# Two-layer cross-attention with MLP in split fp32: two weight loads, one transpose and two accumulator clears moved to later places

## The chip, the cores and the metric

The kernel runs on one core of one Trainium2 chip. The metric is device microseconds (us) of one execution. Beside the timed runs there is one profiled execution, from which all rows below are taken. Engines are PE (TensorE), ACT (ScalarE), DVE (VectorE), POOL (GpSimd) and SP (SyncE, which here only issues transfers); "SPq" in a row is a transfer that SP's queue issues.

## The reference

Shapes are batch 2, 256 query tokens and 512 context tokens, width 256, 16 heads of 128, MLP width 1024. Everything is fp32.

```
h = layer_norm(x);  x = x + cross_attention_1(h, ctx)
h = layer_norm(x);  x = x + cross_attention_2(h, ctx)
h = layer_norm(x);  x = x + gelu(h @ w_fc1 + b_fc1) @ w_fc2 + b_fc2

cross_attention(q_in, kv_in):
    q, k, v = q_in @ wq + bq, kv_in @ wk + bk, kv_in @ wv + bv      # per head
    k, v gain one learned row each (bias_k, bias_v)
    return (softmax(q k^T / sqrt(128)) v) @ wo + bo
```

## The kernel before

Every fp32 product is made of three TensorE passes over operands split into a rounded part (`_hi`) and the rest (`_lo`): hi x lo, lo x hi and hi x hi. The splits are made by ACT (rounding) and DVE or POOL (the rest).

**Stages.** A prologue, then layer 0, then layer 1, then the MLP. A layer has 16 heads in 8 pairs. Pairs are numbered through both layers: 0 to 7 and 8 to 15, and the work around one pair is a step. In each layer the first pair runs `first_step`, six pairs run `step` in a hardware loop (`Fori`), and the last runs `last_step`. A step handles four units u = 0 to 3 (two heads by two batches): scores, softmax, context (probabilities by values), output into the accumulators `acc`; meanwhile it projects queries, keys and values of the next pair.

**Turning the probabilities.** Context needs the probabilities transposed. DVE transposes 32x32 blocks of `probs` into `blocks` (L868), SP writes them to a scratch tensor in DRAM (`spill<-blocks`, L261, 512 KB each) and reads them back rearranged, four transfers of 128 KB for each unit (L271), into `wf2_hi` and `wf2_lo`, which serve as spare room until the MLP (rows show them as `wf_hi<-spill` and `wf_lo<-spill`). ACT rounds what landed into `pT_hi` (L601), DVE or POOL makes `pT_lo`, and PE's context reads both. SP may read a unit back only when its write has landed: `hold(spilled[u], ...)` stands ahead of the four reads.

**Order.** The order of every engine is written out by hand, and each engine runs its own list in that order with semaphore waits between engines. SP's list is one queue: weights and blocks go through it in the order of the code. In `step` SP issues the loads of `wk` (pair + 2) and `wo` (pair), writes units 0 and 1, reads them back, does the same for units 2 and 3, and issues the loads of `wq` and `wv` for later pairs. ACT's list has in `step`: `round_moved(pair, layer, 0)`, `round_moved(pair, layer, 1)`, then `round_o(pair - 1, 3)`, so the rounding of the last unit's context stands behind two roundings of landed blocks. PE's `step` ends with `project_k(3)`, a wait for `o_split` and `unit_output(3)`, the product by `wo` of that last unit.

**MLP weights.** `load_mlp(part)` brings 256 KB into one of two halves of `wf_raw` (L247); `split_mlp(part)` on POOL splits it. Parts 0 and 1 are loaded before step 0 and split by POOL in the prologue and the first step of layer 1. Parts 2 and 3 reuse the two halves; POOL splits them only after the last step of layer 1 (L352, L354). Parts 4 and 5 of the remaining four follow behind the last step.

**First step of layer 1.** PE computes four score tiles, clears both accumulators (`clear_acc`, L1267: zeros by zeros, start of the accumulation), computes the queries of batch 1, for which it waits for `h_split_late` (POOL, L409), and the third value tile `project_v(2)`, then the next scores, which wait for `q_split` (DVE, L838).

**MLP.** The hidden layer has 16 tiles n: 8 column tiles for batch 0, then 8 for batch 1. The h of batch 1 (for n from 8) is transposed from `z_sb` by four PE transposes (`transpose_z(LAYERS, 1, "mlp")`, L1273) between tiles of batch 0. ACT applies gelu (L811), DVE splits each result in program order (L1172, L1174), with the scaling of batch 1's h (L962) ahead of its tile 2 and the split of that h (L971) ahead of its tile 3. Output products run six tiles behind (`mlp_output(n - 6, t)`); the last six tiles' outputs run behind all hidden tiles, first t = 1 into `ps_ctx`, then t = 0 into `acc`.

Of the kernel before, what the change touches and what calls it, by code (L numbers as in the profile page):

```python
# [12 lines left out]
BATCH, QLEN, CLEN, D = 2, 256, 512, 256  # L13
# [57 lines left out]
def build_program(nc, spill, x_in, ctx_in, wq_in, wk_in, wv_in, wo_in, vrows_in, head_rows_in,  # L71
                  dim_rows_in, out_rows_in, wf1_in, wf2_in, out):
    with ExitStack() as stack:
# [131 lines left out]
        def _(sp):  # L205
            def load_wk(n):
                sp.dma_start(wk_raw[:].rearrange("p c n -> p (c n)"), wk_in[:, bass.ds(n * DC * PW, DC * PW)]).then_inc(wk_loaded, LOAD)

            def load_wq(n):
                sp.dma_start(wq_raw[:].rearrange("p c n -> p (c n)"), wq_in[:, bass.ds(n * DC * PW, DC * PW)]).then_inc(wq_loaded, LOAD)  # L210
# [5 lines left out]
            def load_wo(n):  # L216
                sp.dma_start(wo_raw[:].rearrange("p h n -> p (h n)"), wo_in[:, bass.ds(n * 2 * D, 2 * D)]).then_inc(wo_loaded, LOAD)
# [20 lines left out]
            def load_mlp(part):  # L238
                if part < WF1_PARTS:
                    src = wf1_in[:, 2 * PW * part:2 * PW * (part + 1)].rearrange("p (c n) -> p c n", c=DC)  # L240
                    dst = wf_raw[:, part % 2, :].rearrange("p (c n) -> p c n", c=DC)
                else:
                    src = wf2_in[:, 2 * D * (part - WF1_PARTS):2 * D * (part - WF1_PARTS + 1)].rearrange("p (f n) -> p f n", n=D)
                    dst = wf_raw[:, part % 2, :].rearrange("p (f n) -> p f n", n=D)
                if part >= 2:
                    sp.wait_ge(wf_split, part - 1)
                sp.dma_start(dst, src).then_inc(wf_loaded[part % 2], LOAD)  # L247
# [7 lines left out]
            def write_blocks(pair, layer, u, first):  # L255

                done = pair - layer
                if not first or layer > 0:
                    hold(landed[u], QB * LOAD * done)
                hold(blocks_ready, NU * done + u + 1)  # L260
                sp.dma_start(spill[u].rearrange("p g r -> p (g r)"),  # L261
                             blocks[:, u % 2, :, :, :, :].rearrange("p g c q b -> p (g c q b)")).then_inc(spilled[u], LOAD)
# [11 lines left out]
            def step(pair, layer, first=False, wq=True, wv=True):  # L274
                if first:

                    if layer > 0:
                        sp.wait_ge(blocks_ready, NU * (pair - layer))
                        sp.wait_ge(landed[0], QB * LOAD * (pair - layer))
                    sp.sem_inc(blocks_ready, 1)  # L280
                    sp.sem_inc(landed[0], QB * LOAD)
                    sp.sem_inc(spilled[0], LOAD)
                sp.wait_ge(wk_split, pair + 2)
                load_wk(pair + 2)
                if first:
                    sp.wait_ge(wq_split, pair + 2)
                    load_wq(pair + 2)
                else:
                    sp.wait_ge(wo_split, pair)
                    load_wo(pair)  # L290
                for half in range(2):
                    units = [u for u in (2 * half, 2 * half + 1) if u > 0 or not first]
                    for u in units:
                        write_blocks(pair, layer, u, first)
                        if first:
                            read_blocks(pair, layer, u, first)
                    if not first:
                        for u in units:
                            read_blocks(pair, layer, u, first)
                if wq:  # L300
                    sp.wait_ge(wq_split, pair + 3)
                    load_wq(pair + 3)
                if wv:
                    sp.wait_ge(wv_split, pair + 2)
                    load_wv(pair + 2)

            def last_step(pair, final=False):
                if not final:
                    sp.wait_ge(wk_split, pair + 2)
                    load_wk(pair + 2)  # L310
                sp.wait_ge(wo_split, pair)
                load_wo(pair)
                if not final:
                    sp.wait_ge(wo_split, pair + 1)
                    load_wo(pair + 1)
                    sp.wait_ge(wv_split, pair + 2)
                    load_wv(pair + 2)
# [5 lines left out]
                step(pair, 0)  # L323
            last_step(PAIRS - 1)
            step(PAIRS, 1, first=True)
            for part in range(2, 4):
                load_mlp(part)
            with sp.Fori(PAIRS + 1, ALL_PAIRS - 2) as pair:
                step(pair, 1)
            step(ALL_PAIRS - 2, 1, wq=False, wv=False)  # L330
            last_step(ALL_PAIRS - 1, final=True)
            for part in range(4, WF1_PARTS + FT // 2):
                load_mlp(part)
# [850 lines left out]
        def _(pe):  # L1184
# [26 lines left out]
            def project_v(m, where):  # L1211

                for i in range(2):
                    toks = slice((2 * m + i) * P, (2 * m + i + 1) * P)
                    last = product(ring[V_BANKS[where][m]][:, i * PW:(i + 1) * PW],
                                   [(cT_hi[:, c, toks], cT_lo[:, c, toks], wv_hi[:, c, :], wv_lo[:, c, :]) for c in range(DC)])
                last.then_inc(v_filled, 1)
# [45 lines left out]
            def clear_acc(n, b):  # L1263

                if n > 0:
                    pe.wait_ge(x_ready, BATCH * (n - 1) + b + 1)
                pe.matmul(acc[b][:], zeros[:, 0:P], zeros[:], start=True, stop=False)  # L1267
# [64 lines left out]
            def first_step(pair, layer):  # L1332
                pe.wait_ge(k_split, NK * pair + 1)
                pe.wait_ge(q_split, NQ * (pair + layer) + 1)
                pe.wait_ge(v_summed, NV * pair + 1)
                scores(0, 0, "first")
                scores(0, 1, "first")
                pe.wait_ge(q_split, NQ * (pair + layer + 1))
                pe.wait_ge(v_summed, NV * pair + 2)
                scores(1, 0, "first")  # L1340
                pe.wait_ge(k_split, NK * (pair + 1))
                scores(1, 1, "first")
                if layer > 0:
                    for b in range(BATCH):
                        clear_acc(layer, b)
                pe.wait_ge(h_split_late, layer + 1)
                project_first_q(0, 1, layer)
                project_first_q(1, 1, layer)
                pe.wait_ge(exp_done, NS * pair + 1)
                project_v(2, "first")  # L1350
                pe.wait_ge(q_split, NQ * (pair + layer + 1) + 1)
                scores(2, 0, "first")
                pe.wait_ge(exp_done, NS * pair + 3)
                scores(2, 1, "first")
                pe.wait_ge(q_split, NQ * (pair + layer + 2))
                scores(3, 0, "first")
                pe.wait_ge(v_summed, NV * pair + 3)
                scores(3, 1, "first")
                pe.wait_ge(p_ready_pool, NORMS_POOL * pair + 1)
                transpose_first(0, layer)  # L1360
                pe.wait_ge(p_ready_pool, NORMS_POOL * pair + 2)
                pe.wait_ge(exp_done, NS * pair + 4)
                transpose_first(1, layer)
                pe.wait_ge(wq_split, pair + 2)
                pe.wait_ge(exp_done, NS * pair + 5)
                project_q(0, "first")
                pe.wait_ge(exp_done, NS * pair + 6)
                project_v(3, "first")
                pe.wait_ge(exp_done, NS * pair + 7)
                project_k(0, "first")  # L1370
                pe.wait_ge(exp_done, NS * (pair + 1))
                project_q(1, "first")
                pe.wait_ge(first_split, layer + 1)
                project_k(1, "first")
                pe.wait_ge(pT_split[0], pair - layer + 1)
                project_k(2, "first")
                pe.wait_ge(q_split, NQ * (pair + layer + 3))
                project_k(3, "first")
# [232 lines left out]
            keep_warm(KEEP_WARM)  # L1611
            hidden_first()
            for n in range(2, NG):
                if n == 5:
                    transpose_z(LAYERS, 1, "mlp")
                if n == FT:
                    pe.wait_ge(h_split, LAYERS + 2)
                hidden_layer(n)
                if n >= G_LAG:
                    for t in range(QTB):  # L1620
                        mlp_output(n - G_LAG, t)
# [53 lines left out]
```

## Time and profile before

| what | value |
|---|---|
| time, median of 3 runs | 498.99 us (498.9, 498.99, 500.34) |
| span of the profiled execution | 497.4 us |
| median less span | 1.6 us |
| PE busy | 489.4 us, 98% |
| POOL, DVE, ACT busy | 414.2, 391.4, 331.2 us |
| DMA queue of SP | 82.28 MB |

The profiled execution's own time is recorded as its span, from the first to the last instruction; the three timed runs are other executions. PE's ends are modelled: two matmuls of 256 columns start 0.12 us apart while each is shown with 0.28 us, so a busy PE can hide a gap of up to some 0.16 us, and longer gaps are read from starts.

### The profile page before, as it was taken

Reading aid. Unit: us, or ns where it says so; the run is one execution under the profiler, and the core shown is the slowest. Engines: PE = TensorE matmul, PEld = TensorE weight load, DVE = VectorE, ACT = ScalarE, POOL = GpSimd, SP = SyncE. Lnnn points to the kernel's source line nnn. Section 1 sums busy time; section 2 is a strip of 40 time slices with the busy share of each in tenths; the row PEclk is TensorE's granted clock in tenths of the full one; section 3 lists DMA queues with packets and bytes.
Section 4 is the critical chain, followed back from the end, with each engine's and each line's share of the span. In section 5 each row is a group of like instructions: output and inputs, shape, how many; then the busy total and the mean of one; then the engine's idle time right before and its main releaser. Section 6 shows DMA issues by size and latency. Waiting matters only on the chain.

```text
span 497.4 us, 11021 instructions
## 1 busy us (share of the span) xinstructions
PE 489.4 (98%) x3228; PEld 444.8 (89%) x3228; DVE 391.4 (79%) x911; ACT 331.2 (67%) x727; POOL 414.2 (83%) x387
## 2 busy tenths in 40 slices
PE   8999999999999999999999989999999999999997
PEld 6888998998999898999988879989989989999997
DVE  4889878888878878856789868788878888766896
ACT  3677867667776867665486866758676677768541
POOL 4877989989898998996597969989989898999542
DMA  8435886756667676612115776675866566640001
GB/s 278 141 97 174 273 240 204 199 189 194 183 205 196 208 214 190 192 43 65 42 43 194 239 255 169 209 223 179 235 190 193 193 195 186 198 120 1 23 23 42
DMA packets 52901, 82.56 MB, mean 166 GB/s; under 512 B 5882, under 2 KB 33934, under 8 KB 52878
## 3 DMA queue, kind: packets, MB, share of 16 engines
q1 hardware_dynamic: 52878, 82.28, 54.1%
q8 instruction: 11, 0.18, 0.2%
q14 instruction: 12, 0.10, 0.1%
HBM read 53.42 MB, written 28.84 MB: 165 GB/s over the span
## 4 chain that ended last, share of the span: by engine, by line
PE 85%; POOL 4%; issue 3%; DVE 3%; DMA 3%; ACT 1%; SPq 1%; POOLq 0%; ACTq 0%; DVEq 0%
PE ring L1190 62%; PE ps_ctx L1190 10%; PE acc L1190 10%; DMA spill<-blocks 1%; PE ring L1236 1%; POOL probs L422 1%; DMA wf_hi<-spill 1%; DMA probs<-ctx_in 1%; SPq L271 1%; POOL v_lo L415 1%; POOL wf_lo L354 1%; DVE pT_lo L890 0%; PE ring L1545 0%; DVE h_lo L971 0%; PE ring L1273 0%
## 5 line engine op out<-in xcount | busy, mean ns | idle before, releaser
L905 DVE TENSOR_REDUCE row_max<-ring 128x1 f32<-128x512 f32 x112 | 76.1, 688 | 27.4 <-PE ring L1190 27.2
L634 ACT ACTIVATE probs<-ring,shift 128x512 f32<-128x512 f32 x112 | 76.5, 684 | 18.8 <-DVE shift L910 18.6
L415 POOL TENSOR_TENSOR v_lo<-v_sum,v_hi 128x512 fp32r<-128x512 f32 x64 | 83.0, 1299 | 2.7 <-ACT v_hi L584 2.7
L868 DVE STREAM_TRANSPOSE blocks<-probs 128x512 f32<-128x512 f32 x108 | 70.1, 687 | 5.5 <-POOL probs L422 5.2
L422 POOL TENSOR_SCALAR probs<-probs,inv 128x512 f32<-128x512 f32 x80 | 55.6, 702 | 19.8 <-DVE inv L918 19.7
L427 POOL TENSOR_TENSOR pT_lo<-wf_lo,pT_hi 128x1024 fp32r<-128x1024 f32 x28 | 67.1, 2419 | 0.0
L1190 PE MATMUL ring<-pT_lo,v_hi 128*128 128x256 f32 x208 | 58.4, 281 | 0.2 <-DVE pT_lo L890 0.2
L566 ACT ACTIVATE k_hi<-ring,cols 128x512 fp32r<-128x512 f32 x57 | 37.8, 689 | 30.7 <-PE ring L1190 30.6
L1190 PE MATMUL ring<-pT_hi,v_hi 128*128 128x256 f32 x208 | 58.0, 279 | 0.0
L1190 PE MATMUL ring<-pT_hi,v_lo 128*128 128x256 f32 x208 | 58.0, 279 | 0.0
L1190 PE MATMUL ring<-wv_lo,cT_hi 128*128 128x256 f32 x196 | 54.9, 280 | 0.0
L1190 PE MATMUL ring<-wv_hi,cT_lo 128*128 128x256 f32 x196 | 54.7, 279 | 0.0
L1190 PE MATMUL ring<-wv_hi,cT_hi 128*128 128x256 f32 x196 | 54.7, 279 | 0.0
L591 ACT ACTIVATE probs<-probs,inv 128x512 f32<-128x512 f32 x48 | 33.4, 726 | 21.8 <-DVE inv L918 21.8
L1190 PE MATMUL ring<-cT_lo,wk_hi 128*128 128x512 f32 x118 | 46.6, 395 | 0.0
L1190 PE MATMUL ring<-cT_hi,wk_hi 128*128 128x512 f32 x118 | 46.4, 393 | 0.0
L1190 PE MATMUL ring<-cT_hi,wk_lo 128*128 128x512 f32 x118 | 46.3, 393 | 0.0
L1190 PE MATMUL ring<-k_lo,q_hi 128*128 128x512 f32 x112 | 44.2, 395 | 0.2
L1190 PE MATMUL ring<-k_hi,q_lo 128*128 128x512 f32 x112 | 44.0, 393 | 0.0
L1190 PE MATMUL ring<-k_hi,q_hi 128*128 128x512 f32 x112 | 43.9, 392 | 0.0
L427 POOL TENSOR_TENSOR pT_lo<-wf_hi,pT_hi 128x1024 fp32r<-128x1024 f32 x14 | 33.8, 2411 | 11.4 <-ACT pT_hi L601 11.4
L584 ACT ACTIVATE v_hi<-v_sum 128x512 fp32r<-128x512 f32 x64 | 40.4, 631 | 3.9 <-DVE v_sum L847 2.3
(208 smaller groups left out, 1640.7 us busy)
## 6 DMA issues: line engine op xcount, KB each, us to landing
spill<-blocks SPq DMA_DIRECT2D x54, 512.0 KB, 2.9
wf_lo<-spill SPq DMA_DIRECT2D x112, 128.0 KB, 3.2
wf_hi<-spill SPq DMA_DIRECT2D x104, 128.0 KB, 3.1
wk_raw<-wk_in SPq DMA_DIRECT2D x17, 256.0 KB, 2.8
wq_raw<-wq_in SPq DMA_DIRECT2D x17, 256.0 KB, 3.6
wv_raw<-wv_in SPq DMA_DIRECT2D x16, 256.0 KB, 3.8
vrows<-vrows_in SPq DMA_DIRECT2D x16, 256.0 KB, 4.1
wo_raw<-wo_in SPq DMA_DIRECT2D x16, 256.0 KB, 2.7
```

The costliest lines, as they stand in the source:

```text
L271: sp.dma_start(moved_to(u)[BLK * g:BLK * (g + 1), :, :], spill[u].rearrange("(i a) g r -> a i g r", a=BLK)[:, :, g, :]).then_inc(landed[u] ...
L354: pool.tensor_tensor(lo, raw, hi.bitcast(F32), ALU.subtract).then_inc(done, 1)
L415: pool.tensor_tensor(v_lo[:, 2 * m:2 * m + 2, :], v_sum[:, m % 2, :].rearrange("p (t c) -> p t c", c=PW), v_hi[:, 2 * m:2 * m + 2, :].bitc ...
L422: pool.tensor_scalar(probs[:, u, q, :], probs[:, u, q, :], inv[:, u, q:q + 1], 0.0, ALU.mult, ALU.add).then_inc(p_ready_pool, 1)
L427: pool.tensor_tensor(pT_lo[:, u % 2, :, :].rearrange("p c (i q) -> p c i q", i=QB), moved(u), pT_hi[:, u % 2, :, :].bitcast(F32).rearrange ...
L566: act.activation(k_hi[:, h, b * CLEN:(b + 1) * CLEN], ring[K_BANKS[where][j]][:], ACT.Identity, bias=column(BK, pair, h, where)).then_inc( ...
L584: act.activation(v_hi[:, 2 * m:2 * m + 2, :], v_sum[:, m % 2, :].rearrange("p (t c) -> p t c", c=PW), ACT.Copy).then_inc(v_rounded, 1)
L591: act.activation(probs[:, u, q, :], probs[:, u, q, :], ACT.Copy, scale=inv[:, u, q:q + 1]).then_inc(p_ready_act, 1)
L634: act.activation(probs[:, u, q, :], ring[S_BANKS[where][QTB * u + q]][:], ACT.Exp, bias=shift[:, u, q:q + 1], scale=SCALE, accum_out=row_s ...
L868: last = dve.transpose(blocks[:, u % 2, :, :, q, :].rearrange("p g c b -> p c g b"), probs[:, u, q, :].rearrange("p (c g b) -> p c g b", g ...
L905: dve.reduce_max(row_max[:, u, q:q + 1], ring[S_BANKS[where][QTB * u + q]][:], AX_X).then_inc(max_done, 1)
L1190: ins = pe.matmul(out_ap, a, b, start=start and i == 0, stop=stop and i == len(passes) - 1)
```

## The change

Three pieces of code are put in later places; nothing is added or removed.

```diff
@@ sync @@
             step(PAIRS, 1, first=True)
-            for part in range(2, 4):
-                load_mlp(part)
             with sp.Fori(PAIRS + 1, ALL_PAIRS - 2) as pair:
                 step(pair, 1)
             step(ALL_PAIRS - 2, 1, wq=False, wv=False)
+            for part in range(2, 4):
+                load_mlp(part)
             last_step(ALL_PAIRS - 1, final=True)
@@ tensor, first_step @@
                 scores(1, 1, "first")
-                if layer > 0:
-                    for b in range(BATCH):
-                        clear_acc(layer, b)
                 pe.wait_ge(h_split_late, layer + 1)
                 project_first_q(0, 1, layer)
                 project_first_q(1, 1, layer)
                 pe.wait_ge(exp_done, NS * pair + 1)
                 project_v(2, "first")
+                if layer > 0:
+                    for b in range(BATCH):
+                        clear_acc(layer, b)
                 pe.wait_ge(q_split, NQ * (pair + layer + 1) + 1)
@@ tensor, MLP @@
             for n in range(2, NG):
-                if n == 5:
+                if n == 6:
                     transpose_z(LAYERS, 1, "mlp")
```

On SP, at the end of step 8 (the first of layer 1), where the hardware loop over steps 9 to 13 begins. The row `wf_raw<-wf_in` is the pair of MLP loads.

```order
 L213 DMA wv_raw<-wv_in 128x512
 L214 DMA vrows<-vrows_in 128x512
-L247 DMA wf_raw<-wf_in 128x512 x2
-L328 UNCONDITIONAL_BRANCH
-L328 ISA
+L326 UNCONDITIONAL_BRANCH
+L326 ISA
 L207 ISA
 L207 DMA wk_raw<-wk_in 128x512
```

The two MLP loads no longer stand between the loads of `wv` and `wk`; the branch rows differ in their line number only.

On SP, from step 14 into the last step.

```order
 L261 DMA spill<-blocks 128x1024 x2
 L271 DMA wf_lo<-spill 32x4x256 x8
+L247 DMA wf_raw<-wf_in 128x512 x2
 L217 DMA wo_raw<-wo_in 128x512
 L247 DMA wf_raw<-wf_in 128x512 x2
```

The loads now stand behind the last eight reads of blocks and ahead of the last load of `wo`.

On PE, in the MLP: `ring1` holds hidden tile 4, `ring2` tile 5, `ring3` tile 6.

```order
 L1190 MATMUL ring1<-h_hi,wf1_hi 128x256
-L1273 MATMUL ps_ctx<-ident,z_sb 128x128 x4
 L1190 MATMUL ring2<-h_lo,wf1_hi 128x256
...
 L1190 MATMUL ring2<-h_hi,wf1_hi 128x256
+L1273 MATMUL ps_ctx<-ident,z_sb 128x128 x4
 L1190 MATMUL ring3<-h_lo,wf1_hi 128x256
```

The four transposes stand behind the six matmuls of tile 5 and no longer ahead of them. The orders of DVE, ACT and POOL do not change.

## Rows read from the trace of the kernel before

**Rows 1.** The page: span, and busy time by engine.

```profile
span 497.4 us, 11021 instructions
...
PE 489.4 (98%) x3228; PEld 444.8 (89%) x3228; DVE 391.4 (79%) x911; ACT 331.2 (67%) x727; POOL 414.2 (83%) x387
```

**Rows 2.** Waits of PE over the span: us in total, times, longest us.

```profile
PE acc L1190 <- DVE o_lo L898: 1.4, 1, 1.4
```

**Rows 3.** Timeline of PE at the end of step 9: start, us, instruction [idle before].

```profile
294.90 0.40 PE L1190 MATMUL ring<-cT_hi,wk_hi 128*128 128x512 f32 x1
296.74 0.39 PE L1190 MATMUL acc<-wo_lo,o_hi 128*128 128x256 f32 x1 [1.44 <-DVE o_lo L898]
```

**Rows 4.** Timeline of ACT and DVE at the same place.

```profile
292.46 1.06 ACT L601 ACTIVATE pT_hi<-wf_hi 128x1024 fp32r<-128x1024 f32 x1 [3.43 <-DMA wf_hi<-spill]
...
294.74 1.06 ACT L601 ACTIVATE pT_hi<-wf_hi 128x1024 fp32r<-128x1024 f32 x1 [1.22 <-DMA wf_hi<-spill]
...
296.20 0.48 DVE L898 SCALAR_TENSOR_TENSOR o_lo<-ps_ctx,cols,o_hi 128x256 fp32r<-128x256 f32 x1 [3.72 <-ACT o_hi L624]
```

**Rows 5.** Timeline of SP's queue in step 9, issues only.

```profile
278.33 0.91 SPq L247 DMA_DIRECT2D wf_raw<-wf_in  x2
...
280.84 2.17 SPq L261 DMA_DIRECT2D spill<-blocks  x2
288.02 3.66 SPq L271 DMA_DIRECT2D wf_hi<-spill  x8
```

**Rows 6.** Timeline of SP's queue in step 1, the same place of layer 0.

```profile
52.22 2.17 SPq L261 DMA_DIRECT2D spill<-blocks  x2
57.01 3.92 SPq L271 DMA_DIRECT2D wf_hi<-spill  x8
```

**Rows 7.** Timeline of ACT and DVE in step 1.

```profile
61.30 1.06 ACT L601 ACTIVATE pT_hi<-wf_hi 128x1024 fp32r<-128x1024 f32 x1 [0.86 <-DMA wf_hi<-spill]
...
65.07 0.48 DVE L898 SCALAR_TENSOR_TENSOR o_lo<-ps_ctx,cols,o_hi 128x256 fp32r<-128x256 f32 x1 [1.24 <-ACT o_hi L624]
```

**Rows 8.** Timeline of PE: the first matmuls of steps 1, 7, 9 and 15.

```profile
42.20 0.39 PE L1190 MATMUL ring<-k_lo,q_hi 128*128 128x512 f32 x1
...
207.04 0.39 PE L1190 MATMUL ring<-k_lo,q_hi 128*128 128x512 f32 x1
...
270.80 0.39 PE L1190 MATMUL ring<-k_lo,q_hi 128*128 128x512 f32 x1
...
437.59 0.39 PE L1190 MATMUL ring<-k_lo,q_hi 128*128 128x512 f32 x1
```

**Rows 9.** Timeline from step 14 into the MLP: SP's queue, ACT, POOL.

```profile
434.00 5.47 SPq L271 DMA_DIRECT2D wf_lo<-spill  x8
...
446.03 1.04 ACT L601 ACTIVATE pT_hi<-wf_lo 128x1024 fp32r<-128x1024 f32 x1
...
468.41 0.62 POOL L352 TENSOR_SCALAR wf_hi<-wf_raw 128x512 fp32r<-128x512 f32 x1 [0.93 <-DVE z_sb L951]
```

**Rows 10.** Timeline of POOL, PE and PE's weight loads in the first step of layer 1.

```profile
249.86 1.44 POOL L409 TENSOR_TENSOR h_lo<-h_full,h_hi 128x256 fp32r<-128x256 f32 x2 [0.47 <-ACT h_hi L642]
...
251.16 0.62 PE L1267 MATMUL acc<-zeros 128*128 128x512 f32 x2
251.61 0.28 PE L1190 MATMUL ring<-h_lo,wq_hi 128*128 128x256 f32 x1
...
254.64 0.19 PEld L1190 LDWEIGHTS ring<-k_lo,q_hi 128*128 128x128 f32 x1 [0.28 <-DVE q_lo L838]
```

**Rows 11.** Timeline of PE and DVE in the MLP.

```profile
474.86 0.76 PE L1273 MATMUL ps_ctx<-ident,z_sb 128*128 128x128 f32 x4 [0.88 <-DVE z_sb L951]
...
477.27 0.75 DVE L971 TENSOR_TENSOR h_lo<-h_full,h_hi 128x256 fp32r<-128x256 f32 x2
...
491.58 0.43 DVE L1174 TENSOR_TENSOR v_lo<-v_sum,v_hi 128x256 fp32r<-128x256 f32 x1
...
492.10 0.34 PE L1190 MATMUL ps_ctx<-wf_lo,v_hi 128*128 128x256 f32 x1
```

**Rows 12.** The chain of waits in the MLP: start, us, what.

```profile
477.76 0.71 PE ring L1190 x6
```

## The prediction

> **What bounds the kernel now.** I read the page first: PE is busy for 489.4 of 497.4 us [rows 1]. The end can only come earlier where PE stands still, or where it does work that could be left out, and this change leaves none out. So next I read the waits of PE. The longest single wait is 1.4 us, for `o_lo` [rows 2]; it happens once. The timeline places it at the end of step 9, the second step of layer 1: the last matmul of `project_k(3)` starts at 294.90, and the first of `unit_output(3)` at 296.74 [rows 3]. No other PE wait falls between the first step of layer 1 and the end of the last one but small ones in the last step. The other two places that the change touches are a short wait of 0.28 us in the first step of layer 1 [rows 10] and one of 0.88 us in the MLP [rows 11].
>
> **Why step 9 waits.** Going back from the wait: `o_lo` was made at 296.20, because DVE had idled 3.72 us for ACT, and ACT had idled 3.43 us, until 292.46, for blocks read back from DRAM [rows 4]. `round_moved` for units 0 and 1 stands ahead of `round_o(pair - 1, 3)` in ACT's list, so late blocks hold back PE's last output of the pair before. SP issued the reads of unit 0 at 288.02, though the write that they wait for had been issued at 280.84 [rows 5], 7.18 us before. At 278.33, just ahead of that write, SP had issued the two MLP loads, 512 KB [rows 5].
>
> Layer 0 shows the same step without these loads. Its step 1 starts at 42.20, step 9 at 270.80 [rows 8]: 228.60 apart. The writes, at 52.22 and 280.84, are 228.62 apart; the reads, at 57.01 and 288.02, are 231.01 apart [rows 5, 6]. From write to reads it is 4.79 us in step 1 and 7.18 us in step 9. So 2.39 us are added behind the write, with the same wk, wo, wq and wv loads around it in both. ACT begins with the blocks at 61.30 in step 1 and 292.46 in step 9 (231.16 apart), `o_lo` begins at 65.07 and 296.20 (231.13 apart) [rows 4, 7].
>
> **The change part by part.**
>
> *The two loads leave step 9.* Their removal should turn step 9 into the image of step 1. `o_lo` would end at 65.07 + 0.48 + 228.60 = 294.15 [rows 7, 8], before PE even starts its last key matmul at 294.90 [rows 3], so PE doesn't wait and 0.75 us of slack is left. What it is worth I read from PE's own offset between the layers: 228.60 at steps 1 and 9, and 437.59 - 207.04 = 230.55 at steps 15 and 7 [rows 8]. Between them layer 1 loses 1.95 us against layer 0, the wait of 1.44 us and the part of the gap that modelled ends hide; the offset also shows that the loss is never caught up. Bounds: nothing, if the 2.39 us have another cause, and 1.95 us, since step 1 has no wait left to give. I take 1.95, as the twin step has the same code, the same neighbours in SP's queue and the same times to some hundredths up to the write. SP also saves the 0.91 us in which it issued the two loads [rows 5], ahead of wk and wo; step 1 has the same order without them, so this is in the 1.95 already.
>
> *The loads enter between step 14 and the last step.* They come behind the eight reads that SP issues from 434.00 to 439.47 [rows 9]. Both their waits, for POOL's splits of parts 0 and 1, were met in the first step of layer 1, so SP stops for nothing. Behind them on SP are the last load of wo, which has to wait for POOL anyway, and the loads of parts 4 and 5. What they can hold up are the blocks of unit 3, whose reads are the last issued. In step 9 the last read was issued by 288.02 + 3.66 = 291.68 [rows 5], and ACT began with its blocks at 294.74, after idling for them [rows 4]: 3.06 us. So unit 3 lands near 439.47 + 3.06 = 442.5, and ACT takes it at 446.03 [rows 9], with no wait: 3.5 us of cover. A delay as large as the whole 2.39 us would still be hidden. The cost is nothing, and the cover to watch is that 3.5 us. POOL splits part 2 at 468.41 [rows 9], nearly 28 us behind the load's new place.
> The Trainium skill, in "DMA: Bandwidth & Descriptors", section "Rules for kernel authors", advises to issue a transfer early and wait for it late. By that rule this move is a step back, and the sum would be no gain at step 9 or a new wait for `wf_raw` at the MLP. The rows here speak for the opposite at this place, since the early transfer took the queue from a later one that was needed sooner.
>
> *The clears move behind the third value tile.* Before, two clears run from 251.16, and the queries start at 251.61: 0.45 us [rows 10]. The queries also need `h_split_late`, met at 249.86 + 1.44 = 251.30 [rows 10]. Without the clears they start at 251.34, 0.27 us earlier, and PE idles 0.18 us instead of clearing. From there to the next scores it was 254.64 - 251.61 = 3.03 us, of which the last 0.28 us were a wait for `q_lo` [rows 10], a chain that hangs on the queries themselves and so also moves by 0.27. PE's own work ends near 251.34 + 2.75 + 0.45 = 254.54, the chain at 251.34 + 3.03 = 254.37; the scores start at the later, up to 0.1 us before the old 254.64. I take 0.05. Bounds: 0.27 gained if the clears were free, 0.18 lost if the new idle time adds and the old one stays.
>
> *The transposes move behind hidden tile 5.* PE idles 0.88 us until 474.86 for `z_sb`; a hidden tile is 0.71 us [rows 11, 12]. Tile 5 fits into the gap: from 473.98 to 474.69, and the transposes start at 474.86 as before. The h of batch 1 is not later. Its split ends at 477.27 + 0.75 = 478.02 [rows 11], and hidden tile 8, which needs it, comes up at 474.86 + 0.76 + 4 x 0.71 = 478.46. So PE runs 0.71 us ahead of before. But DVE doesn't: its order and its starting point (`z_sb`, then the transposes) are unchanged, and in the 28 rows from 477.27 to 491.58 none shows idle time. It hands over the last tile at 491.58 + 0.43 = 492.01, and the matmul that needs it started at 492.10 [rows 11], only 0.09 us later. PE will wait there some 0.6 us instead. What gets through is 0.05 us; the bounds are 0 and 0.71. What is late next is DVE's splitting of the gelu results.
>
> **Sum.** 1.95 + 0.05 + 0.05 = 2.05 us off a span of 497.4, which gives 495.3. The median of the runs stands 1.6 us above the span, and I carry that over: 498.99 - 2.05 = 496.9, said as 497.0, 0.4% faster. A measurement of this kernel can tell about 0.3% from no change, 1.5 us, so the forecast lies not far outside it.
>
> **The rivals.**
>
> *The gap in step 9 stays, in whole or in part.* The queue there also carries wq, wv, wk and wo, and the two writes of 512 KB. If these fill it whether or not the MLP loads are ahead, the reads come late again. For it: the wait named in the chain is for the write's landing, not for an MLP load. Against it: step 1 has all the same transfers and no wait. Time: 498.99 - 0.1 = 498.9 if all of it stays, 497.9 with half of it. 0.16.
>
> *The new place costs more than the old one (slower).* If the two loads share the transfer engines with the reads of step 14 rather than follow them, unit 3 of pair 14 lands late, ACT's `round_moved(pair - 1, 3)` holds up what is behind it, and PE's `context(3)` waits in the last step. It decides from a delay of 3.5 us on, more than the 2.39 us that the loads cost in step 9. Were it twice that, 4.78 us, PE would lose 1.3 us: with the step 9 gap still there 500.3, without it 498.2. Against it: the reads are issued ahead, the cover is larger than any delay the trace shows, and neither ACT nor PE waits in the last step for anything transferred. 0.04.
>
> *The tail gives its 0.71 us too.* If DVE gets through its list sooner because PE hands tiles over earlier, the whole of the filled gap counts: 496.3. For it: PE's gap is real. Against it: DVE shows no idle time to give back. 0.05.
>
> **How the numbers follow.** The forecast has 0.75. With the third rival 0.80 lies over 0.3% faster; no change has 0.17, nearly all from the first rival and a little from the second; slower by over 0.3% has 0.03, as even the second rival's price has to come out above 1.5 us. The range goes from 496.3, the tail's gain or some scatter, to 498.7, which takes in most of the cases where part of the step 9 gap stays.
>
> **What would show it.** In the profile after: PE's wait list has no wait for `o_lo` of 1 us or more; SP issues the reads of step 9 near 285.6 and ACT has blocks near 289.9; PE's starts of step 9 and step 15 are 1.95 us closer to each other than 166.79 us [rows 8]. In the last step neither ACT nor PE waits for a transfer. In the first step of layer 1 the wait for `q_lo` is gone and one for `h_lo` of under 0.2 us appears. In the MLP the wait at the transposes shrinks from 0.88 to about 0.2 us, and one of about 0.6 us appears at the first matmul of the last tile's output into `ps_ctx`. The prediction is wrong if the reads of step 9 still come 7 us behind the write, or if time is lost after 439.

## The result and the profile after

| | before | changed |
|---|---|---|
| median of 19 runs each | 499.21 us (497.86 to 501.95) | 497.59 us (496.78 to 499.44) |
| ratio, with its 95% interval | | 0.9968 [0.9958, 0.9978] |
| span of the profiled execution | 497.4 us | 495.0 us |
| own time of that execution | | 496.78 us |
| PE busy | 489.4 us | 489.1 us |

The changed kernel is 1.6 us faster, by the interval between 1.1 and 2.1 us. The two profiled executions differ by 2.4 us. The profiled one of the changed kernel was its fastest of 19, so the stage numbers matter more than its total.

The page of the changed kernel, as in [rows 1]:

```profile
span 495.0 us, 11021 instructions
PE 489.1 (99%) x3228; PEld 444.5 (90%) x3228; DVE 391.2 (79%) x911; ACT 331.0 (67%) x727; POOL 413.7 (84%) x387
```

All waits of PE in the changed kernel (us in total, times, longest us), where [rows 2] stood before:

```profile
PE ring L1261 <- POOL zeros L430: 1.3, 1, 1.3
PE ring L1190 <- DVE h_lo L971: 0.7, 1, 0.7
PE ps_ctx L1190 <- DVE v_lo L1174: 0.5, 1, 0.5
PE ring L1545 <- DMA probs<-ctx_in: 0.3, 1, 0.3
PE ps_ctx L1273 <- DVE z_sb L951: 0.2, 1, 0.2
PE ring L1190 <- DVE pT_lo L890: 0.2, 1, 0.2
```

There is no wait for `o_lo` any more. The waits for `zeros`, `ctx_in` and `h_lo` lie in the prologue. The one for `v_lo` is the new wait at the last MLP tile, and the one for `z_sb` what is left at the transposes.

**Step 9.** The timeline of SP's queue in the changed kernel, against [rows 5]:

```profile
278.14 0.34 SPq L207 DMA_DIRECT2D wk_raw<-wk_in  x1
278.68 0.34 SPq L217 DMA_DIRECT2D wo_raw<-wo_in  x1
280.44 2.17 SPq L261 DMA_DIRECT2D spill<-blocks  x2
284.99 3.66 SPq L271 DMA_DIRECT2D wf_hi<-spill  x8
```

The reads come 284.99 - 280.44 = 4.55 us behind the write, where it was 7.18. The write itself took 4.5 us from its issue to its landing, and 7.1 before, so in both kernels the reads leave as soon as it has landed. ACT, DVE and PE follow, against [rows 3, 4]:

```profile
289.28 1.06 ACT L601 ACTIVATE pT_hi<-wf_hi 128x1024 fp32r<-128x1024 f32 x1 [0.61 <-DMA wf_hi<-spill]
...
293.04 0.48 DVE L898 SCALAR_TENSOR_TENSOR o_lo<-ps_ctx,cols,o_hi 128x256 fp32r<-128x256 f32 x1 [0.98 <-ACT o_hi L624]
...
294.54 0.39 PE L1190 MATMUL ring<-cT_hi,wk_hi 128*128 128x512 f32 x1
294.77 0.28 PE L1190 MATMUL acc<-wo_lo,o_hi 128*128 128x256 f32 x1
```

`o_lo` ends at 293.52, 1.25 us before PE's last key matmul hands over at 294.77, and PE goes from one to the other without a gap (0.23 us is the usual distance of such matmuls).

**The new place of the loads.** SP's queue from step 14 into the last step:

```profile
431.69 5.23 SPq L271 DMA_DIRECT2D wf_lo<-spill  x8
436.96 0.91 SPq L247 DMA_DIRECT2D wf_raw<-wf_in  x2
```

In the last step ACT idles only for PE and DVE, never for a transfer.

**First step of layer 1.** PE, and its weight loads, against [rows 10]:

```profile
250.58 0.39 PE L1190 MATMUL ps_ctx<-k_hi,q_hi 128*128 128x512 f32 x1
251.00 0.39 PE L1190 MATMUL ring<-h_lo,wq_hi 128*128 128x256 f32 x1
...
253.81 0.31 PEld L1267 LDWEIGHTS acc<-zeros 128*128 128x128 f32 x2
254.17 0.19 PEld L1190 LDWEIGHTS ring<-k_lo,q_hi 128*128 128x128 f32 x1
```

PE now idles 0.19 us (251.00 - 250.58 - 0.23) ahead of the queries. The wait for `q_lo` is gone.

**MLP.** PE at the transposes and at the last tile, and DVE behind POOL's residuals, against [rows 11]:

```profile
472.55 0.76 PE L1273 MATMUL ps_ctx<-ident,z_sb 128*128 128x128 f32 x4 [0.18 <-DVE z_sb L951]
...
489.75 0.39 PE L1190 MATMUL ps_ctx<-wf_lo,v_hi 128*128 128x256 f32 x1 [0.52 <-DVE v_lo L1174]
```

```profile
484.58 3.24 POOL L402 TENSOR_TENSOR x_res<-x_sb,out_rows 128x256 f32<-128x256 f32 x4 [4.68 <-DVE v_lo L1174]
```

```profile
484.41 0.29 DVE L1172 CAST v_hi<-v_sum 128x256 fp32r<-128x256 f32 x1
484.74 0.86 DVE L1174 TENSOR_TENSOR v_lo<-v_sum,v_hi 128x256 fp32r<-128x256 f32 x1
485.52 0.83 DVE L1172 CAST v_hi<-v_sum 128x256 fp32r<-128x256 f32 x1
486.38 0.84 DVE L1174 TENSOR_TENSOR v_lo<-v_sum,v_hi 128x256 fp32r<-128x256 f32 x1
487.15 0.82 DVE L1172 CAST v_hi<-v_sum 128x256 fp32r<-128x256 f32 x1
488.01 0.43 DVE L1174 TENSOR_TENSOR v_lo<-v_sum,v_hi 128x256 fp32r<-128x256 f32 x1
```

**Where the 2.4 us of the span came from**, by PE's starts of the same matmul before and after: 1.95 from step 9 on; about 0.35 ahead of layer 1, which is 0.54 in the prologue less the 0.17 that step 1 took longer; 0.01 in the first step of layer 1; 0.07 in the MLP. The change touches nothing ahead of layer 1, so that part is scatter between executions. Of the rest, the 1.95 is the change's; 0.08 is too little to tell from scatter, as the table below shows for the MLP.

### The profile page after: what moved, and what is told of

Its sections match the earlier page's. It is cut to its first block, busy times and chain, and to the rows that moved or that the text cites. A ratio compares the mean times of both kernels' runs of the same rounds, so it can differ in the third digit from the quotient of the medians.

```text
span 495.0 us, 11021 instructions
## 1 busy us (share of the span) xinstructions
PE 489.1 (99%) x3228; PEld 444.5 (90%) x3228; DVE 391.2 (79%) x911; ACT 331.0 (67%) x727; POOL 413.7 (84%) x387
## 2 busy tenths in 40 slices
DMA packets 52901, 82.56 MB, mean 167 GB/s; under 512 B 5882, under 2 KB 33934, under 8 KB 52878
## 4 chain that ended last, share of the span: by engine, by line
PE 91%; DVE 6%; DMA 1%; POOL 1%; ACT 1%; issue 0%; DVEq 0%; POOLq 0%
PE ring L1190 68%; PE ps_ctx L1190 11%; PE acc L1190 9%; PE ring L1236 1%; DVE v_lo L1174 1%; DVE k_hi L1172 1%; DVE k_lo L1174 1%; DMA probs<-ctx_in 1%; DVE v_hi L1172 1%; DVE h_lo L971 0%; DVE pT_lo L890 0%; PE ring L1545 0%; DVE z_sb L951 0%; PE ring L1273 0%; DVE k_lo L825 0%
## 5 line engine op out<-in xcount | busy, mean ns | idle before, releaser
L825 DVE SCALAR_TENSOR_TENSOR k_lo<-ring,cols,k_hi 128x512 fp32r<-128x512 f32 x57 | 41.3, 745 | 2.1 <-ACT k_hi L566 0.4
```

What stands on the lines that cost most here:

```text
L825: dve.scalar_tensor_tensor(out=k_lo[:, h, part], in0=ring[K_BANKS[where][j]][:], scalar=column(BK, pair, h, where), in1=k_hi[:, h, part].b ...
```

## The experiments

The stages below are distances between the same instruction in two steps, read from each kernel's timelines of PE and SP: PE from step 9 to step 10 and from step 1 to step 2, SP's write to its reads in steps 9 and 1, and PE from the first transposes of the MLP, those of batch 0, to its last matmul. All in us.

| kernel | PE 9→10 | write→reads, step 9 | PE 1→2 | write→reads, step 1 | MLP |
|---|---|---|---|---|---|
| before | 26.83 | 7.18 | 25.04 | 4.79 | 26.47 |
| changed | 25.03 | 4.55 | 25.21 | 5.60 | 26.40 |
| e1_loads_only | 25.04 | 4.15 | 26.27 | 6.57 | 26.36 |
| e2_loads_back | 27.27 | 6.86 | 25.03 | 4.85 | 26.42 |
| e4_tiny_loads | 25.03 | 4.80 | 25.86 | 5.98 | 26.45 |
| e3_one_load | 26.23 | 6.16 | 25.63 | 6.07 | 26.40 |
| e5_four_loads | 27.38 | 5.91 | 25.75 | 6.19 | 26.46 |
| e7_two_loads_step1 | 25.03 | 5.03 | 26.54 | 6.56 | 26.39 |
| e8_changed_again | 25.05 | 5.65 | 26.39 | 6.57 | 26.39 |
| e6_z_at_7 | 25.04 | 4.56 | 25.09 | 5.56 | 27.27 |
| x1_residual_early | 25.04 | 5.57 | 25.29 | 5.78 | 25.95 |
| x2_weights_behind_reads | 25.03 | 2.91 | 25.27 | 3.29 | 26.47 |
| x3_both | 25.03 | 2.85 | 25.58 | 3.38 | 25.97 |

From step 9 to 10 PE wins 26.83 - 25.03 = 1.80 us at once, and 1.95 by step 15 (166.08 to 164.13 us from step 9 to the same late matmul of PE in step 15).

The MLP column says how far the third piece can be read: with the transposes at their old place it is 26.47 (before) and 26.36 (e1), at the new one and with the rest of the MLP unchanged 26.39 to 26.47.

### Only the loads moved: e1_loads_only

The kernel before with the first piece of the diff alone.

> The kernel before with the two MLP loads alone moved behind step 14; clears and transposes stay. Theory (the 512 KB ahead of the writes of step 9 delay them, and that is the gain): PE's wait for o_lo at the end of step 9 is gone, steps 9 and 15 start 164.8 us apart, and nearly all of the gain is here: 1.95 us, ratio 0.996 to 0.997. The waits of 0.28 us for q_lo and 0.88 us for z_sb stay as before. Rival (the gain comes from clears and transposes, or from all three together): under 0.5 us faster, ratio 0.999 or more.

Measured: 497.28 us (496.25 to 499.4, 12 runs), ratio 0.9969 [0.9951, 0.9987] against 498.94 of the kernel before, timed beside it. That is the whole of the change's 0.9968. Step 9 lost its wait, and the one at the transposes stayed, at 0.89 us. Its profiled execution had something new, though, at the end of step 1, on PE:

```profile
66.12 0.40 PE L1190 MATMUL ring<-cT_hi,wk_hi 128*128 128x512 f32 x1
66.92 0.38 PE L1190 MATMUL acc<-wo_lo,o_hi 128*128 128x256 f32 x1 [0.40 <-DVE o_lo L898]
```

No instruction up to there differs from the kernel before. Step 1 is not always the free twin that it was in the profile of before. Of the 1.24 us that it took beyond the shortest one (25.03, e2), some 0.7 lie at this wait (a gap of 0.57 by starts, and 0.1 in the matmuls right behind it). The other 0.5 lie much earlier, 5.9 us into the step; e8 below takes that up.

### The loads put back: e2_loads_back

```diff
             step(PAIRS, 1, first=True)
+            for part in range(2, 4):
+                load_mlp(part)
             with sp.Fori(PAIRS + 1, ALL_PAIRS - 2) as pair:
                 step(pair, 1)
             step(ALL_PAIRS - 2, 1, wq=False, wv=False)
-            for part in range(2, 4):
-                load_mlp(part)
```

This leaves the clears and the transposes as the change has them.

> The changed kernel with the two MLP loads put back behind step 8. Theory: PE waits 1.4 us for o_lo at the end of step 9 again, the reads of step 9 come about 7.2 us behind the write, and what clears and transposes bring together is 0.1 us: ratio 0.9998, no difference that can be timed. Rival (the filled gap of 0.71 us in the MLP reaches the end): 0.7 to 0.8 us faster, ratio 0.9985.

Measured: 499.55 us (498.51 to 501.1, 12 runs), ratio 1.0008 [0.9989, 1.0026]: the other two pieces alone give nothing that can be told. The wait is back, 1.90 us by PE's timeline, and so are the reads at 6.86 us behind the write:

```profile
294.22 0.40 PE L1190 MATMUL ring<-cT_hi,wk_hi 128*128 128x512 f32 x1
296.52 0.39 PE L1190 MATMUL acc<-wo_lo,o_hi 128*128 128x256 f32 x1 [1.90 <-DVE o_lo L898]
```

With e1 this settles which piece carries the gain. It does not say yet what of the loads costs it: SP's time to issue them, or their bytes.

### Issue time or bytes: e4_tiny_loads

The changed kernel with two extra loads of 4 KB each at the old place, into a buffer of their own that nobody reads.

```diff
             step(PAIRS, 1, first=True)
+            for i in range(2):
+                sp.dma_start(extra[:, i, :], wf1_in[:, 8 * (i % 2):8 * (i % 2 + 1)]).then_inc(extra_loaded, LOAD)
             with sp.Fori(PAIRS + 1, ALL_PAIRS - 2) as pair:
```

> The changed kernel with two extra loads at the old place behind step 8, of 8 columns each (4 KB in place of 256 KB) into a small buffer that nothing reads. SP spends the same two issues there, the queue carries almost no bytes. Theory (bytes in the queue delay the write): no PE wait for o_lo, the reads of step 9 come 4.5 to 4.8 us behind the write. Rival (it is SP's 0.9 us of issuing, or two more entries in the queue): the reads come 5.4 us or more behind the write, or the wk load starts 0.9 us later and with it part of the wait comes back.

Measured: 497.89 us in a single execution, span 496.1. SP's queue in step 9:

```profile
278.82 0.91 SPq L329 DMA_DIRECT2D extra<-wf_in  x2
...
281.41 2.17 SPq L263 DMA_DIRECT2D spill<-blocks  x2
286.21 3.66 SPq L273 DMA_DIRECT2D wf_hi<-spill  x8
```

SP spends the same 0.91 us on issuing, the reads come 4.80 us behind the write, and PE has no gap (25.03). The two small loads also make as many packets as two of 256 KB: the profile counts 53189 packets here and in e7 below, 52901 in the changed kernel. So it is the bytes. The Trainium skill, in "DMA: Bandwidth & Descriptors", section "Queues, rings and completion order", says that each transfer engine takes up descriptors in the order of its ring; e4 against e2 agrees in so far as what lies ahead of the write delays it, and two large loads do so where two tiny ones do not.

### Fewer and more bytes: e3_one_load, e5_four_loads

e3 puts `load_mlp(2)` at the old place and leaves `load_mlp(3)` at the new one. e5 is the changed kernel with four extra loads of 256 KB at the old place, again into a buffer of their own.

> The changed kernel with one of the two MLP loads (part 2, 256 KB) at the old place behind step 8, the other behind step 14. Theory (the delay is in proportion to the bytes ahead of the write): from write to reads about 5.8 us, 1.2 us more than without and 1.2 us less than with both; slack of 1.2 us eats most of it, so PE's gap at the end of step 9 is 0 to 0.3 us, not half of 1.6. Rival (any load there costs the whole): the gap is 1 us or more.

> The changed kernel with four extra loads of 256 KB (1 MB) at the old place, into a buffer of their own that nothing reads: twice the bytes of the kernel before. Theory: from write to reads about 9.4 us, 2.4 us more than with two loads, and since the slack is used up by then all of that reaches PE: the wait at the end of step 9 grows from 1.4 to about 3.8 us. Rival (the wait is set by something other than the queue): it stays near 1.4 us.

Measured, e3: 498.55 us in a single execution (498.11 for the kernel before beside it), span 496.7. The reads are 6.16 us behind the write, where 5.8 was expected: half the bytes brought 1.6 of the 2.6 us of delay, in one execution each. PE lost 1.20 us from step 9 to 10, but only 0.5 of it is the gap for `o_lo`, where in the kernel before all 1.80 stood at that gap. Another gap, of 0.48 us by starts, stood ahead of 283.68, for ACT's `probs`. ACT was late there because it had waited for blocks of the step before:

```profile
281.23 1.06 ACT L601 ACTIVATE pT_hi<-wf_lo 128x1024 fp32r<-128x1024 f32 x1 [1.73 <-DMA wf_lo<-spill]
```

SP took 3.00 us to issue those four reads, from 274.89 on, where it takes 1.73 in the changed kernel, and it issued them ahead of the MLP load (279.36). So this gap is not the load's. In e2 they took 2.85 us. Why they are slow in some executions is open.

Measured, e5: 501.58 us in a single execution, span 499.8. PE's gap at `o_lo` was 297.60 - 295.22 - 0.23 = 2.15 us, not the 3.8 expected. SP's queue tells why:

```profile
278.48 1.86 SPq L329 DMA_DIRECT2D extra<-wf_in  x4
...
281.23 1.45 SPq L219 DMA_DIRECT2D wo_raw<-wo_in  x1
283.04 0.91 SPq L263 DMA_DIRECT2D spill<-blocks  x2
288.95 3.66 SPq L273 DMA_DIRECT2D wf_hi<-spill  x8
```

SP was held 1.45 us at a load of `wo` that is issued in 0.34 elsewhere, and the write itself went out late, at 283.04. Counted from PE's start of step 9, the reads are issued 17.83 us in, against 17.22 (before) and 17.88 (e2) with 512 KB. But e2 issued its loads 8.43 us in, late by the slow reads just named, while e5 issued its own 7.36 us in and the kernel before 7.53. So the time from the first load's issue to the reads compares better: 7.39 us with the tiny loads (e4), 8.19 with 256 KB (e3), 9.69 and 9.45 with 512 KB (before, e2), 10.47 with 1 MB. These are single executions, but more bytes made the reads later each time; the first 512 KB added about 2.2 us and the second about 0.9. The delay is not proportional to the bytes, and that part of e5's expectation is refuted. e5 also lost more further on: from step 9 to the matmul of step 15 it took 168.13 us, 4.00 more than the changed kernel, of which 2.35 fall before step 10. The last section takes up the other 1.65.

### The same bytes in the other layer: e7_two_loads_step1

The changed kernel with two extra loads of 256 KB behind step 0, into a buffer of their own.

```diff
             step(0, 0, first=True)
+            for i in range(2):
+                sp.dma_start(extra[:, i, :], wf1_in[:, 512 * (i % 2):512 * (i % 2 + 1)]).then_inc(extra_loaded, LOAD)
             with sp.Fori(1, PAIRS - 1) as pair:
```

> The changed kernel with two extra loads of 256 KB into a buffer that nothing reads, at the end of step 0, so that they stand in layer 0 where the two MLP loads stood in layer 1. Theory (the place in the queue makes the wait, nothing particular to layer 1): PE waits for o_lo at the end of step 1, 1.2 us or more, and step 2 starts 26.8 us or more behind step 1 instead of 25.0 to 25.3; step 9 is free of a wait. Rival (layer 1 is different): step 1 stays under 26 us.

Measured: 498.9 us in a single execution, span 497.1. PE at the end of step 1:

```profile
66.40 0.40 PE L1195 MATMUL ring<-cT_hi,wk_hi 128*128 128x512 f32 x1
67.91 0.38 PE L1195 MATMUL acc<-wo_lo,o_hi 128*128 128x256 f32 x1 [1.12 <-DVE o_lo L903]
```

The wait moved to layer 0 and step 9 stayed free (25.03). The cause travels with the bytes. The step took 26.54 us, under the 26.8 expected, and the next kernel shows that step 1 can wait without these loads too.

### How steady the twin is: e8_changed_again

The changed kernel, unaltered, timed beside the last variants.

> The changed kernel itself, as the measure for the two versions beside it. Steps 9 to 15 take 164.1 us with no wait at the end of step 9. Step 1, whose writes stand behind five loads in both kernels, takes 25.0 to 26.3 us, as in the profiles so far. Ratio to before 0.996 to 0.998.

Measured: 498.02 us (496.71 to 499.62, 12 runs), ratio 0.9971 [0.9957, 0.9985]. The profiled execution was the slowest of the 12, at 499.62. In it PE waited at the end of step 1, with not one extra byte:

```profile
67.50 0.40 PE L1190 MATMUL ring<-cT_hi,wk_hi 128*128 128x512 f32 x1
68.53 0.38 PE L1190 MATMUL acc<-wo_lo,o_hi 128*128 128x256 f32 x1 [0.63 <-DVE o_lo L898]
```

Step 1 took 26.39 us, and the reads came 6.57 us behind the write. The code up to the end of step 1 is the same in ten of the thirteen kernels of the table (all but e7 and the two that move weights there, x2 and x3), and there PE's step 1 ranges from 25.03 to 26.39 us, write to reads from 4.79 to 6.57. The whole step mixes two waits, though. By starts, the gap for `o_lo` is 0.80 us here and 0.57 in e1, the two longest without extra loads, and 1.28 in e7. So step 1 sits at the edge of the same stall, and e7's loads brought 0.5 us more of it than any execution without them. The other wait stands 5.6 to 6 us into the step. There PE waits for ACT's `probs`, and ACT, up to 0.84 us, for blocks of step 0 that are read back late. It costs 0.4 us in e8, 0.5 in e1 and nothing in e7, in which ACT has no such wait. Step 9 without the loads never left 25.03 to 25.05 us.

### One hidden tile later still: e6_z_at_7

```diff
-                if n == 6:
+                if n == 7:
                     transpose_z(LAYERS, 1, "mlp")
```

> The changed kernel with the transposes of batch 1 one MLP tile later still (behind tile 6). Theory (h of batch 1 starts DVE's list, which sets the end): PE has no gap for z_sb any more, but the transposes start 0.5 us later than z_sb is ready, h and every DVE split behind it move by 0.5 us, PE waits for them at the last tile about 0.7 us or at hidden tile 8, and the end comes 0.5 us later than in the changed kernel. Rival (PE's own work sets the end of the MLP): the end comes 0.15 us earlier.

Measured: 497.54 us in a single execution, span 495.7. The MLP stretch grew by 27.27 - 26.40 = 0.87 us, where +0.5 was expected. Behind tile 6 stands tile 0's output product as well, six matmuls, and only then come the transposes:

```profile
473.52 0.60 PE L1273 MATMUL ps_ctx<-ident,z_sb 128*128 128x128 f32 x4
```

The first half of `z_sb` was ready at 472.38, so the transposes came 1.1 us late and not 0.5, hidden tile 8 then waited 1.0 us for the `h_lo` that follows from them, and the last tile still waited 0.6 for `v_lo`. The gap ahead of the transposes has room for one tile, not two.

### Take the cover off the tail: x1_residual_early

DVE's tiles run 0.83 us where POOL adds `x_res` beside them and 0.29 or 0.43 elsewhere (rows above). The changed kernel with POOL's residuals moved to where DVE has room:

```diff
@@ gpsimd, last step, ahead of inverse_deviation(layer + 1, 0) @@
+                if final:
+                    pool.wait_ge(x_ready, BATCH * layer + 1)
+                    residual(LAYERS, 0)
@@ gpsimd, MLP @@
             inverse_deviation(LAYERS, 1)
+            pool.wait_ge(h_filled, BATCH * LAYERS + 2)
+            residual(LAYERS, 1)
             pool.wait_ge(h_split, LAYERS + 2)
             split_mlp(4)
             split_mlp(5)
-            pool.wait_ge(g_split, NG - 4)
-            residual(LAYERS, 0)
-            residual(LAYERS, 1)
```

> The changed kernel with POOL's four residual additions of the MLP taken from beside DVE's last tiles: two go to the last step, behind the first new x, two behind the transposes of batch 1. Theory (DVE's splitting of the gelu results sets when PE may do the last tile, and it is slow there because POOL's additions run beside it): the DVE instructions of tiles 12 to 14 shrink from 0.83 to 0.29 and 0.43 us, PE's wait of 0.52 us at the last tile's output is gone, and the end comes 0.6 us earlier than in the changed kernel; 2.6 us faster than before, ratio 0.995 to 0.9955. Rival (another bound sits right behind, or DVE is slowed as much at the new places): the wait stays at 0.3 us or more, no gain over the changed kernel.

Measured: the MLP stretch shrank from 26.40 to 25.95 us and the wait for `v_lo` is gone. DVE at the same tiles:

```profile
486.23 0.29 DVE L1174 CAST v_hi<-v_sum 128x256 fp32r<-128x256 f32 x1
486.56 0.43 DVE L1176 TENSOR_TENSOR v_lo<-v_sum,v_hi 128x256 fp32r<-128x256 f32 x1
```

So what made PE wait at the last tile was DVE's pace, and that pace was POOL's doing. No kernel has POOL's edit without the third piece of the change, so how much of the gain needs both is not shown. The gain of 0.45 us falls short of the expected 0.6 because a new gap of 0.18 us opened at hidden tile 8. Timed, it is 497.74 us (496.1 to 500.18, 12 runs), ratio 0.9968 [0.9949, 0.9987], which can't be told from the changed kernel.

### Weights behind the reads: x2_weights_behind_reads, x3_both

If bytes ahead of the write delay the reads, `wk` and `wo` do too. x2 is the changed kernel with these two loads behind the reads of units 0 and 1, in every step but a layer's first; x3 adds the edit of x1.

```diff
@@ sync, step @@
-                sp.wait_ge(wk_split, pair + 2)
-                load_wk(pair + 2)
                 if first:
+                    sp.wait_ge(wk_split, pair + 2)
+                    load_wk(pair + 2)
                     sp.wait_ge(wq_split, pair + 2)
                     load_wq(pair + 2)
-                else:
-                    sp.wait_ge(wo_split, pair)
-                    load_wo(pair)
...
                             read_blocks(pair, layer, u, first)
+                    if not first and half == 0:
+                        sp.wait_ge(wk_split, pair + 2)
+                        load_wk(pair + 2)
+                        sp.wait_ge(wo_split, pair)
+                        load_wo(pair)
```

> The changed kernel with the loads of wk and wo in every steady step moved behind the writes and reads of units 0 and 1. Theory (every load ahead of the first write of steps 1 and 9 delays it, in some executions up to a wait of PE in step 1): from write to reads under 4 us in steps 1 and 9, step 2 always starts 25.0 us behind step 1, and the scatter and 0.4 us of the mean go: 0.1% faster than the changed kernel. Rival (in the other steps the loads now meet the reads or writes of units 2 and 3 and delay them): PE waits appear in steps 2 to 6 and 10 to 14, slower.

> Both versions in one: wk and wo behind the reads of units 0 and 1, and POOL's residual additions of the MLP at their early places. Theory: the two are apart in time, so both gains add up: 0.45 us in the MLP, 0.4 us in step 1 on the mean, 0.2% faster than the changed kernel, ratio to before 0.995. Rival: what is gained in one place is waited for in the other, no more than 0.05% faster than the changed kernel.

Measured, x2: 497.07 us (496.84 to 497.67, 5 runs), ratio 0.9961 [0.9948, 0.9974]. Its queue in step 9:

```profile
281.27 2.17 SPq L261 DMA_DIRECT2D spill<-blocks  x2
284.18 3.69 SPq L271 DMA_DIRECT2D wf_hi<-spill  x8
288.14 0.37 SPq L207 DMA_DIRECT2D wk_raw<-wk_in  x1
288.70 0.37 SPq L217 DMA_DIRECT2D wo_raw<-wo_in  x1
```

The reads follow 2.9 us behind the write in step 9 and 3.3 in step 1, and PE waits for no `o_lo` in either. Still, step 1 took 25.27 us here and 25.58 in x3, where 25.0 was expected. What is left is the earlier of the two waits, which this edit does not touch; in x3:

```profile
45.79 1.06 ACT L605 ACTIVATE pT_hi<-wf_lo 128x1024 fp32r<-128x1024 f32 x1 [0.84 <-DMA wf_lo<-spill]
...
47.57 0.50 PE L1194 MATMUL ring<-h_lo,wq_hi 128*128 128x512 f32 x1 [0.28 <-ACT probs L638]
```

x3: 496.64 us (495.94 to 498.38, 11 runs), ratio 0.9956 [0.9941, 0.9971], span 494.8. It has the lowest median of all, 1.4 us under the 498.02 of the changed kernel timed beside it (e8). That it beats the kernel before is shown. Against the changed one, its 11 runs have a mean 1.2 us below that of e8's 12, with a 95% interval of 0.4 to 2.0 us worked out from the scatter of both, so it very likely beats that one too, though only this one set of runs says so.

## Why the prediction was right, and where it was off

497.0 us was forecast, within 496.3 to 498.7, and 497.59 measured. The rival in which the gap at step 9 stays is refuted, and so is the one in which the new place costs more.

*Two loads leave step 9, -1.95 us.* Right in mechanism, and in size by PE's starts. PE's steps 9 and 15 are 1.95 us closer together, the reads moved from 7.18 to 4.55 us behind the write, ACT had its blocks at 289.28 (289.9 was said) and `o_lo` ended well ahead of its use. e1 and e2 show that these loads alone carry the gain, e4 that it is their bytes. The Trainium skill's advice in "DMA: Bandwidth & Descriptors", section "Rules for kernel authors", to issue a transfer early, would have kept the loads where they were, if read as the earlier the better; e1 measured the opposite here, 0.9969. They are still early at the new place: issued at 436.96, and first used by POOL at 466.09.

*The loads' new place, 0.* Right: neither ACT nor PE waits for a transfer behind step 14. That the cover is 3.5 us wide was not tried.

*The clears, -0.05 us.* The steps came as forecast: idle 0.19 us ahead of the queries, the wait for `q_lo` gone. From the first scores of layer 1 to step 9 it is 22.46 us, against 22.47, so 0.01 and not 0.05. A term of this size can't be told from scatter in the time.

*The transposes, -0.05 us.* The steps came as forecast, but the 0.07 us in the stretch shows no gain: e1, with the transposes at their old place, has the shorter stretch, 26.36 against 26.40. The wait there went from 0.88 to 0.18 us, and the new one at the last tile is 0.52 by the profile, 0.68 by starts. The 0.71 us of tile 5 moved to the tail, as the prediction said. Its rival, that the tail gives 0.71 too, is refuted. The prediction named DVE's pace as what is late next; what it missed is that POOL sets that pace, as x1 shows.

*From the span to the time, +1.6 us.* This step was off by 0.2 us. The executions whose span and own time are both on record have 1.8 us between them (496.78 and 495.0 of the changed kernel; 497.83 and 496.0 of e1), and the 1.6 came from a median and a span of different executions: 495.3 + 1.8 would have said 497.1. The remaining 0.5 us of the measured 497.59 is a timed gain of 1.62 us where 2.05 was forecast. The interval of 1.1 to 2.1 us holds the 2.05 at its edge, so this may be scatter. The twin argument took step 1 from one execution, at its best, 25.04 us; e8 and e1 show that step 1 can lose 1.4 and 1.2 us, some 0.9 and 0.7 of it at the same wait for `o_lo`, and in e8 the prologue was 1.3 us longer too. But the kernel before runs the same code there, so this alone does not make the gain smaller. Whether part of the 0.5 us has a cause is open, since only single executions are profiled.

*What the experiments got wrong.* The dose is not linear, and e6 and x1 were each mis-sized by 0.15 to 0.4 us, e6 because tile 0's output product stood ahead of the transposes as well, x1 because of the new gap at hidden tile 8. e7's step fell 0.3 us short of the least expected, and x2's step 1 was not free as expected.

## What to carry to other kernels

Look in the same trace for a stage that runs the same code without the suspected neighbour: it prices the change better than a sum of parts, but read more than one execution of it before you call it free, and take its waits apart: two of them can stand in one stage. A load that nobody waits for can still cost, when a store that somebody reads back at once stands behind it in the same queue; put it behind the read-back, and keep only what is due soon ahead. Filling an idle slot of the bounding engine brought nothing here, as the engine that feeds its last tile did not get through sooner.

## What the runs showed of the hardware

- A store and its read-back behind queued loads: 2.9 us with nothing just ahead, 4.2 to 5.7 with `wk` and `wo` ahead, 6.2 with 256 KB more, 6.9 to 7.2 with 512 KB more, all in step 9. With 1 MB more SP itself is held, 1.45 us at one issue that takes 0.34 elsewhere, the write goes out 1.9 us later, and from the first load's issue to the reads it is 10.5 us, against 9.4 to 9.7 with 512 KB.
- The same code in step 1 took 4.8 to 6.6 us for it from one execution to the next, where step 9 kept to 4.2 to 5.7. SP's issue of four reads varied too: 2.2 to 3.2 us for unit 2 of step 0, 1.7 to 3.0 us for unit 3 of step 8.
- DVE beside POOL: 0.83 us for a cast of 128x256 (0.29 alone) and 0.84 for a TENSOR_TENSOR of that size (0.43 alone), while POOL's four `x_res` ran in 3.24 us, 0.81 each. It looks as if each DVE instruction had to let one of POOL's pass. The Trainium skill says in "SBUF — State Buffer", section "Who interferes with whom", that a DVE instruction with two SBUF inputs, or one in a two-port mode, and a GpSimd instruction that reads SBUF contend for a shared port pair, which is an exclusive lock; these rows and x1 agree.
- The clock after an idle stretch. The windows of e5 (us, busy of PE, PEld, DVE, ACT, POOL, granted clock, DMA share, GB/s):

```profile
299.00:300.00 1.00, 1.00 (x4) 0.78 (x3) 1.00 (x2) 0.22 (x1) 1.00 (x1) 0.59 0.84 213
300.00:301.00 1.00, 1.00 (x4) 0.80 (x4) 1.00 (x3) 0.17 (x1) 1.00 (x2) 0.50 1.07 252
301.00:302.00 1.00, 1.00 (x7) 1.00 (x6) 1.00 (x4) 0.04 (x1) 0.92 (x2) 0.50 1.05 236
302.00:303.00 1.00, 1.00 (x8) 1.00 (x7) 0.09 (x1) 0.78 (x2) 1.00 (x2) 0.70 0.96 231
```

PE had stood idle for 2.15 us until 297.60, worked from then on, and was granted 0.50, the 1.2 GHz level, from some point after 299 to some point after 302: matmuls of 512 columns started 0.43 us apart there and not 0.23. In e2, with an idle stretch of 2.07 us at the same place, the granted clock stayed at 1.00 from 297 to 306. The two stretches differ by 0.08 us, and what decided between them is not shown. What was not granted adds up to 0.41 + 0.50 + 0.50 + 0.30 = 1.71 us, about the 1.65 us that e5 lost behind the start of step 10.
